# First attention: score tiles start from maxima laid in PSUM, for seven of nine key tiles

## The edit

Two key tiles of a unit keep the product with the row of maxima. For the other seven, TensorE spreads the row over 128 partitions once a unit (job "row", one matmul for each head), VectorE copies the two banks to `mlaid` in SBUF, and ScalarE copies `mlaid` into the score buffer after the exponential that frees it; the three products then add to what lies there. The groups of a unit change from 5, 3, 1 score tiles, 10, 6, 0 maxima and 4, 3, 2 value tiles to 4, 3, 2, then 8, 6, 2 and 3, 3, 3; the transpose of the maxima ("turn") moves behind the first two output jobs.

```diff
--- before.py
+++ after.py
@@ -437,8 +437,11 @@
-SIDE = ("max", "cmax", "q", "k", "turn", "sum", "inv", "out")
-PAIRED = ("max", "cmax", "out")
+LAID = 2
+SIDE = ("max", "cmax", "q", "k", "turn", "sum", "inv", "out", "row")
+PAIRED = ("max", "cmax", "out", "row")
 def unit_order(j):
@@ -446,9 +449,11 @@
     s, v = [("s", t) for t in range(NKT)], [("v", t) for t in range(NKT)]
     k = [[("k", i)] if j % 2 == 0 else [] for i in range(3)]
     out = [("out", i) for i in range(4)]
-    first = [s[0], *m[0:2], s[1], *m[2:4], s[2], *m[4:6], *k[0], s[3], *m[6:8], s[4], *m[8:10], ("sum", 0), *v[0:4]]
-    second = [("inv", 0), s[5], *m[10:12], s[6], *m[12:14], *k[1], s[7], *m[14:16], *v[4:7]]
-    third = [("cmax", 0), ("cmax", 1), s[8], ("turn", 0), *out[0:2], *k[2], ("q", (j + 2) % UNITS), *out[2:4], *v[7:9]]
+    row = [("row", i) for i in range(2)]
+    first = [*row, s[0], *m[0:2], s[1], *m[2:4], s[2], *m[4:6], *k[0], s[3], *m[6:8], ("sum", 0), *v[0:3]]
+    second = [("inv", 0), s[4], *m[8:10], s[5], *m[10:12], *k[1], s[6], *m[12:14], *v[3:6]]
+    third = [s[7], *m[14:16], ("cmax", 0), ("cmax", 1), s[8], *out[0:2], *k[2], ("turn", 0), ("q", (j + 2) % UNITS),
+             *out[2:4], *v[6:9]]
     return first + second + third
@@ -465,6 +470,7 @@
+    row_at = [first_job[j] + plan[j].index(("row", 1)) for j in range(UNITS)]
     sum_at = [first_job[j] + plan[j].index(("sum", 0)) for j in range(UNITS)]
     last_out = [max(first_job[j] + n for n, (kind, _) in enumerate(plan[j]) if kind == "out") for j in range(UNITS)]
     SPLITS = sum(kind in "qk" for kind, _ in flat)
@@ -498,6 +504,7 @@
         o_sum = al.sb("o_sum", [P, 2 * P])
         ones = al.sb("ones", [P, QUARTER])
         onesr = al.sb("onesr", [P, P], F32R)
+        mlaid = al.sb("mlaid", [P, 2, TB])
         mx = al.sb("mx", [P, 8, 3])
         negmax = al.sb("negmax", [P, 8])
         maxrow = al.sb("maxrow", [8, P], F32R)
@@ -524,6 +531,7 @@
         high_done = al.sem("high_done")
         negmax_done = al.sem("negmax_done")
         row_in = al.sem("row_in")
+        laid = al.sem("laid")
         sc_ready = al.sem("sc_ready")
         exp_done = al.sem("exp_done")
         pv_done = al.sem("pv_done")
@@ -655,6 +663,12 @@
                             nc.scalar.activation(dst, src, ACT.Exp).then_inc(exp_done, 1)
                         else:
                             nc.scalar.activation(dst, src, ACT.Exp, bias=mcol[0:C, j // 2:j // 2 + 1]).then_inc(exp_done, 1)
+                        if LAID <= t + 2 < NKT:
+                            if t + 2 == LAID:
+                                act.wait_ge(side_done, p * JOBS + (PRO + row_at[j] + 1))
+                            act.wait_ge(exp_done, g + 1 + 2)
+                            nc.scalar.activation(sc[(j * NKT + t) % 2][:, :, :], mlaid[:, :, :], ACT.Copy).then_inc(laid, 1)
                     for kind, i in orders[j]:
                         if kind == "s":
@@ -723,6 +737,8 @@
                         dve.wait_ge(row_in, units * 32)
                     nc.vector.tensor_copy(maxrow[:, :], bank[0:8, 0:P]).then_inc(side_done, 1)
+                elif kind == "row":
+                    nc.vector.tensor_copy(mlaid[:, i, :], bank[:, :]).then_inc(side_done, 1)
                 elif kind == "sum":
                     nc.vector.tensor_copy(o_sum[:, :], bank[:, 0:2 * P]).then_inc(side_done, 1)
                 elif kind == "inv":
@@ -806,6 +822,8 @@
                         last = pe.matmul(bank[:, tile * CP:(tile + 1) * CP],
                                          qh[unit % 2][rows, tile * P:(tile + 1) * P], kh[kslot][rows, S:S + CP],
                                          start=(tile == 0), stop=True, skip_group_check=True)
+                elif kind == "row":
+                    last = pe.matmul(bank[:, :], onesr[rows_of[i], :], qm[unit % 2][rows_of[i], :], start=True, stop=True)
                 elif kind == "turn":
                     pe.wait_ge(negmax_done, units)
                     last = pe.transpose(bank[0:8, 0:P], negmax[:, :], ident[:, :])
@@ -836,11 +854,14 @@
                 dst = sc[(j * NKT + t) % 2]
                 k_h, k_l, q_h, q_l, q_m = kh[j // 2], kl[j // 2], qh[j % 2], ql[j % 2], qm[j % 2]
                 keys = slice(t * P, t * P + rows)
-                terms = ((k_h, keys, q_h), (k_h, keys, q_l), (k_l, keys, q_h), (onesr, slice(0, rows), q_m))
+                terms = [(k_h, keys, q_h), (k_h, keys, q_l), (k_l, keys, q_h)]
+                if t < LAID:
+                    terms.append((onesr, slice(0, rows), q_m))
                 for m, (kk, cols, qq) in enumerate(terms):
                     for h in range(2):
                         last = pe.matmul(dst[0:rows, h, :], kk[rows_of[h], cols], qq[rows_of[h], :],
-                                         start=(m == 0), stop=(m == 3))
+                                         start=(m == 0 and t < LAID), stop=(m == len(terms) - 1),
+                                         skip_group_check=(t >= LAID))
                 last.then_inc(sc_ready, 1)
             def values(j, t):
@@ -873,7 +894,10 @@
                     def scores_of(t):
                         g = u * NKT + t
-                        pe.wait_ge(exp_done, g + 1)
+                        if t < LAID:
+                            pe.wait_ge(exp_done, g + 1)
+                        else:
+                            pe.wait_ge(laid, u * (NKT - LAID) + (t - LAID + 1))
                         scores(j, t)
@@ -891,6 +915,8 @@
                             unit = i
                             if j == 2:
                                 pe.wait_ge(wh_done, p + 2)
+                        elif kind == "row":
+                            unit = j
                         elif kind == "k":
                             unit = 2 * ((j // 2 + 1) % 2)
                             if j == 2:
```

## The program it belongs to

```python
def _L0_xattn_ref(x, latents, mask, g1, b1, g2, b2, Wq, Wkv, Wout):
    ...
    xn = layer_norm(x, g1, b1)
    ln_lat = layer_norm(latents, g2, b2)
    q = ln_lat @ Wq
    kv = jnp.concatenate([xn, ln_lat], axis=1) @ Wkv
    k, v = jnp.split(kv, 2, axis=-1)
    ...
    weight = jnp.einsum('bhld,bhnd->bhln', q * scale, k * scale)
    full_mask = jnp.concatenate([mask, jnp.ones((b, l), dtype=bool)], axis=1)
    weight = jnp.where(full_mask[:, None, None, :], weight, neg)
    weight = jax.nn.softmax(weight.astype(jnp.float32), axis=-1).astype(q.dtype)
    out = jnp.einsum('bhln,bhnd->bhld', weight, v)
    out = out.transpose(0, 2, 1, 3).reshape(b, l, heads * dim_head)
    return out @ Wout
...
x = x + _L0_xattn_ref(ctx_1024, _layernorm(x, axis=-1), mask_BxS2_bk0, ...)
```

## The kernel as it stood

| | before |
|---|---|
| time, median of 3 runs | 1553.0 us (1549.66 to 1561.32) |
| time of the profiled execution | 1564.55 us |
| its span | 1562.8 us |
| PE busy | 1339.6 us (86%) |
| DVE busy | 974.6 us (62%) |
| ACT busy | 676.9 us (43%) |
| POOL busy | 710.0 us (45%) |

### Profiler output for the unedited kernel

How to read it: one execution, slowest core, us unless ns; L and a number is a source line. 1 busy time by engine, 2 the same in 40 slices (tenths; PEclk the granted TensorE clock), 3 DMA queues, 4 the chain that set the end, 5 groups by cost and what they waited for, 6 DMA issues and landing times. The chain is left out here.

```text
span 1562.8 us, 24542 instructions
## 1 busy us (share of the span) xinstructions
PE 1339.6 (86%) x8338; PEld 830.5 (53%) x8349; DVE 974.6 (62%) x1751; ACT 676.9 (43%) x897; POOL 710.0 (45%) x323
## 2 busy tenths in 40 slices
PE   6969999999999999999999999979996767579208
PEld 4745555555555555555555555547665555468108
DVE  5265565556656656555656556563886598565984
ACT  5224343444443444343444344335554433347753
POOL 3416667577576675666675676632001322100000
PEclk9979999999999999999999999989997788889659
DMA  5420000000000000000000000032002000000001
GB/s 200 177 58 1 16 15 0 15 15 0 15 15 0 15 15 15 0 16 6 11 15 15 0 15 0 0 107 75 1 1 94 1 1 1 1 1 0 0 1 55
DMA packets 38122, 38.49 MB, mean 25 GB/s; under 512 B 2606, under 2 KB 34714, under 8 KB 38068
## 3 DMA queue, kind: packets, MB, share of 16 engines
q1 hardware_dynamic: 38068, 37.75, 7.3%
HBM read 26.49 MB, written 11.12 MB: 24 GB/s over the span
## 5 line engine op out<-in xcount | busy, mean ns | idle before, releaser
L607 POOL TENSOR_TENSOR att_acc<-att_acc,att_probs 128x1024 f32<-128x1024 f32 (+1 forms) x224 | 531.2, 2371 | 86.9 <-ACT att_probs L655 46.7
L711 DVE TENSOR_REDUCE att_mx<-att_side 128x1 f32<-128x512 f32 x528 | 339.0, 686 | 88.2 <-PE att_side L801 87.1
L655 ACT ACTIVATE att_probs<-att_sc 128x1024 f32<-128x1024 f32 x256 | 261.8, 1025 | 227.9 <-PE att_sc L842 219.6
L850 PE MATMUL att_po<-att_probs,att_v 128*64 128x512 f32 (+1 forms) x1152 | 268.5, 601 | 0.0
L602 POOL TENSOR_TENSOR att_acc<-att_probs 128x1024 f32<-128x1024 f32 x32 | 76.6, 2394 | 245.1 <-ACT att_probs L655 245.1
L850 PEld LDWEIGHTS att_po<-att_probs,att_v 128*64 128x64 f32 (+1 forms) x1152 | 74.2, 136 | 143.1 <-issue 133.2
L737 DVE SCALAR_TENSOR_TENSOR res_x<-att_side,att_o_inv,res_x 128x256 f32<-128x256 f32 x264 | 115.6, 479 | 35.6 <-PE att_side L830 25.3
L842 PE MATMUL att_sc<-att_qh,att_kh 64*128 64x512 f32 (+1 forms) x576 | 126.5, 434 | 7.0 <-ACT att_probs L655 2.8
L801 PE MATMUL att_side<-att_kh,att_qh 64*128 64x512 f32 x528 | 123.6, 463 | 6.6 <-DVE att_mx L711 5.4
L842 PE MATMUL att_sc<-att_qm,att_onesr 64*128 64x512 f32 (+1 forms) x576 | 115.1, 392 | 0.6 <-issue 0.6
L842 PE MATMUL att_sc<-att_qh,att_kl 64*128 64x512 f32 (+1 forms) x576 | 115.5, 396 | 0.0
(11 more groups left out here) (314 smaller groups left out, 2444.8 us busy)
## 6 DMA issues: line engine op xcount, KB each, us to landing
v_scratch<-val_vs SPq DMA_DIRECT2D x16, 512.0 KB
att_v<-v_scratch SPq DMA_DIRECT2D x16, 512.0 KB
moe_raw<-w_upT SPq DMA_DIRECT2D x2, 1408.0 KB
res_x<-x SPq DMA_DIRECT2D x4, 512.0 KB, 6.7
moe_raw<-w_downT SPq DMA_DIRECT2D x2, 1024.0 KB, 6.4
out<-res_x SPq DMA_DIRECT2D x4, 512.0 KB, 2.9
att_qm<-att_maxrow SPq DMA_DIRECT2D x66, 2.0 KB
wv_raw<-L_xattn_Wkv SPq DMA_DIRECT2D x1, 1024.0 KB
```

Of the source, the lines that this page charges most:

```text
L607: nc.gpsimd.tensor_tensor(a[0:rows, :, :], a[0:rows, :, :], slot[0:rows, :, :], ALU.add).then_inc(acc_done, 1)
L655: nc.scalar.activation(dst, src, ACT.Exp).then_inc(exp_done, 1)
L711: nc.vector.tensor_reduce(mx[:, 4 * head + tile, half:half + 1], bank[:, :], AX.X, ALU.max).then_inc(side_done, 1)
L850: last = pe.matmul(po[rows_of[h], :], v[j // 2][0:rows, t, rows_of[h]], pr[0:rows, h, :], start=(t == 0), stop=(t == NKT - 1), skip_group_ ...
```

## Expected

TensorE set the pace, but ScalarE's copies would make tiles wait: +2.8 us of waits less 1.3 us of work, +1.5 us a unit, +48 us over 32 units, near 1600, a little off for key projections: 1595 us, range 1530 to 1632.

## On the chip

The edit cost 4.9% of the run time.

| | before | after |
|---|---|---|
| time, median (4 runs each) | 1557.16 us (1549.66 to 1563.93) | 1633.95 us (1627.42 to 1637.49) |
| ratio, 95% interval | | 1.0494 [1.0453, 1.0535] |
| span of the profiled execution | 1562.8 us | 1630.9 us |
| first row-sum job of the loop to the one behind it (start times in TensorE's timeline) | 907.2 us | 980.1 us |

The change made the kernel 4.9% slower, 77 us. In the two profiled executions, whose spans lie 68 us apart, the loop of the first attention alone grew by 73 us, and the kernel before had a stall of 5.4 us in it that the changed one has not. The prediction had 1595 us with a range up to 1632: right direction, time just outside.

The account below looks back on a forecast made before the run.

Parts of the forecast that it names:

- this chain: Score tiles with two buffers: the third tile waits for exponential, then copy, 2.1 us a tile where 1.28 was the step.
- 0.9 and 0.5: Third group: context maxima's bank waits 0.9 us for VectorE behind tile 7's maxima; query projection waits 0.5 us for an output's bank.
- the last one: Sum over 32 units: +1.5 us each, +48 us, near 1600, a little taken off because key projections fill some gaps.
- The saving forecast for TensorE: Per unit, seven row-term pairs removed, 1.6 us, and one spreading pair added, about 0.3 us: net -1.3 us on TensorE.
- the forecast of 2.8 us a unit: TensorE's waits per unit: new waits with restarts 4.6 us, old ones of about 1.8 us gone, +2.8 us.
- The restarts in that forecast: TensorE's restarts, counted with the new waits in the 4.6 us a unit; no separate size given.
- The other side of the prediction: Copies hide under values and projections, the full 1.3 us a unit comes off: 1511 us; faster by over 1% 0.21.
- old waits of about 1.8 us a unit: Waits in a unit of the kernel before, about 1.8 us, which the prediction counted as gone after the change.

## Afterwards

### Why the prediction was right in its direction and too small

**The main cause of the 77 us is the length of ScalarE's copies.** Each of the seven copies of a unit takes 1029 ns and stands between an exponential and the scores that go into the same buffer. Where score tiles follow one another closely, tiles 2 and 3 now start 2.0 us apart where the step was 1.28. With the copies cut to 4 columns for either head, 180 ns each, and every wait left in place, the kernel took 1572.1 us instead of 1634: 62 us less. With the copies put into the old order of jobs it took 1625.8 us, so they cost nearly as much without the new order. The prediction forecast this chain, and its waits are there in a unit without key projection in its first group: before tiles 2, 3 and 6 it had 0.8, 1.0 and 0.6 us, the trace 0.56, 0.80 and 0.67.

**The order of jobs is the second part.** Alone it took 1598.65 us, with 96 semaphore increments ahead of the loop, with which its returns showed no code loading; less the 16.6 us that these take that is 1582 us, 23 us over the kernel before beside it; a unit grew from 28.46 to 29.37 us. One tile and two maxima move from the first group, which shrinks by 1.3 us, to the third, which grows by 2.0 to 2.4 us; there the context maxima wait 0.78 us for VectorE and the query projection 0.64 us for an output. The prediction had 0.9 and 0.5. The two parts do not simply add: with the copies in, the new order costs only 0.2 us a unit (30.72 to 30.94), since it shortens the group in which tiles wait for copies.

**The step that failed is the last one: the units with key projections.** The prediction added up +1.5 us a unit, +48 us, and then took a little off, "since key projections fill some of the gaps". They add to the cost. The intervals from row-sum job to row-sum job that hold no key projection in their first group grew by 1.65 us (28.44 to 30.09); the two others grew by 2.55 and 4.1 us (28.36 to 30.91, 28.58 to 32.67), so that the mean is +2.5, 79 us over 32 units. The excess of those two over the 1.65 us is 27 us, most of what the sum of +48 us lacks. Between copies of 180 and of 1029 ns the first group grows by 0.95 us without a key projection, by 1.9 us with one and by 2.8 us with one behind new weights. A key projection does fill a gap in the second group (with one it takes 5.66 us with short and with long copies, without one 4.06 and 4.63), but in the first group ScalarE owes it work as well: the weight copies and the high part of the keys stand in ScalarE's list behind the new copies, and the projection waited 2.06 us for the weights (0.70 us before), the row sum up to 1.4 us for the low part of the keys. Behind the 2.06 us the granted clock was 0.50 for 5 us. Moving the weight copies one place ahead, and nothing else, gave 11 us back (1622.7 us); TensorE's idle time in the loop stayed at 126 us, and its busy time fell by 9 us, so that what this gave back was the clock.

**The saving forecast for TensorE was the second term that was off.** The prediction took 1.3 us a unit off TensorE's work, 42 us over the loop; its busy time there fell by 22 us (876.1 to 854.0). Idle time grew by 95 us, and by some 100 us without the one stall of the kernel before; the forecast of 2.8 us a unit makes 90. The restarts in that forecast were not measured apart. In the intervals without a key projection in the first group both terms were too large, 1.0 us of work saved and 2.6 us of idle time added, so that their sum came close to the forecast partly by luck.

**Less work for TensorE was also little time.** With copies of 180 ns TensorE's work in the loop fell by 30 us, and yet a unit was only 0.36 us shorter than with the order alone: the second and third groups shortened by 0.2 to 0.5 us each, the first without a key projection did not (5.80 against 5.44 us). There VectorE has two new copies of 687 ns besides eight maxima of 686; it works without a gap, and a tile of three products still took the 1.28 us of two maxima. No run takes VectorE's copies out, so their share is read from these rows, not isolated. The other side of the prediction, 1511 us with the copies hidden, was out of reach in this order even for copies of 180 ns (1572.1 us). Its old waits of about 1.8 us a unit are not in the trace either: TensorE's idle time in the loop before was 0.9 us a unit.

### What to carry to other kernels

Moving work from the busiest engine to one that is less busy did not pay here, because the new work stood inside a chain that hands the same buffer round; with two buffers, count the longest cycle (scores, exponential, copy, scores), not the shares of busy time. Then look for the next engine in line: with the copies nearly free, VectorE's maxima held the step of the tiles. An engine with 43% of the span busy can still be the one that everything waits for in a stage, and whatever else is in its list, here weights and high parts of keys, is delayed with it. A wait can cost more than its length: what moving the weights gave back was the clock behind their wait, and hardly any waiting. When one part of a change is measured alone, look at the spread of its loop returns first: code loading there can be as large as the effect.

### What the runs showed of the hardware

- Code loading at a loop's return. With the new order of jobs alone, and no copies, six returns of the loop took 3.2 to 5.1 us more than the first, with 54 more packets of the instruction queue than the 27 of the changed kernel, 9 for each stall, 0.89 MB or 16.5 KB a packet; three of the nine come around the stall, the others over the round of the loop behind it. The kernel before had one such stall in its profiled execution (36 packets, one return of 33.76 us among six of 28.3 to 28.4). With the code moved by 96 or 192 instructions there were none, in one profiled execution each. The Trainium skill (Runtime: NRT & Kernel Launch, "Instruction fetch mechanics") describes instruction memory refilled in 16 KiB blocks and a stall when a taken branch leaves the blocks at hand; the packet size agrees, and so does the place of the stall. Why the returns of the same loop stall in one kernel and not in another stays open.
- TensorE's semaphore increments cost 0.16 to 0.17 us each in a row: 16.6 us for 96, 31.0 us for 192.
- After 2.06 us without a matmul, TensorE's granted clock was 0.50 for the next 5 us (matmuls 0.43 us apart instead of 0.23); after the wait of 0.95 us at the same place, with the weights copied earlier, the matmuls kept their 0.39 to 0.50 us. A low clock did not follow every time: in the changed kernel it stood behind six of the eight waits of this length (0.50 to 0.68 over the next 5 us, 1.00 behind the two others), with the weights first behind one of eight waits of 0.95 to 0.98 us (0.66).
